# Patch stage constants on GpSimd, and the phi transposes moved into attention

**Profile.** The page is one execution under the profiler, slowest core; times in us unless marked ns, Lnnn a source line. Parts: engine busy times, 40 slices in busy tenths (PEclk is TensorE's granted clock), DMA queues, the critical chain, the costliest instruction groups (busy, mean ns, idle before and its releaser), DMA issues. The chain is left out here.

```text
span 329.0 us, 7071 instructions; the slowest of 8 cores (319.2 to 329.0 us)
## 1 busy us (share of the span) xinstructions
PE 283.4 (86%) x2728; PEld 206.4 (63%) x2728; DVE 130.5 (40%) x344; ACT 97.4 (30%) x213; POOL 39.9 (12%) x67
## 2 busy tenths in 40 slices
PE   4799599979998989899888899795888799769884
PEld 1458575855775767665576599795456465527663
DVE  6140712885445476211565367753022111102223
ACT  0200414452036560455325576441101110101100
POOL 2000103540001023100032000213011011000000
PEclk9589898975589985759999999997999799979997
DMA  7898301000000000000039999627299999996001
GB/s 115 109 175 149 51 0 52 9 2 0 2 1 0 2 3 0 0 2 2 1 115 299 331 341 336 240 83 271 75 300 324 323 335 344 324 344 231 2 2 62
DMA packets 15204, 44.06 MB, mean 134 GB/s; under 512 B 1518, under 2 KB 6812, under 8 KB 15076
## 3 DMA queue, kind: packets, MB, share of 16 engines
q1 hardware_dynamic: 14156, 41.93, 41.5%
q10 hardware_dynamic: 1016, 1.68, 3.6%
HBM read 41.91 MB, written 0.50 MB: 129 GB/s over the span
## 5 line engine op out<-in xcount | busy, mean ns | idle before, releaser
L1859 DVE COPY ex_hT<-ex_tbank 128x384 f32<-128x384 f32 x16 | 8.9, 557 | 49.6 <-PE ex_tbank L1757 49.6
L1028 DVE TENSOR_REDUCE at_mx<-at_vbank 128x1 f32<-128x326 f32 (+2 forms) x44 | 22.5, 555 | 10.7 <-PE at_vbank L679 10.7
L1841 ACT COPY ex_ys<-ex_ybank 128x192 f32<-128x192 f32 x16 | 4.3, 322 | 68.0 <-PE ex_ybank L1784 68.0
L1797 PE MATMUL ex_cbank<-ex_ys,e2s 128*128 128x193 f32 (+1 forms) x96 | 19.7, 347 | 1.1 <-ACT ex_ys L1841 1.1
L896 ACT CAST at_qT<-at_sbank 128x384 fp32r<-128x384 f32 x24 | 10.6, 491 | 27.7 <-PE at_sbank L646 27.7
L1774 PE MATMUL ex_ybank<-wt_w,ex_hT 64*32 64x192 f32 x480 | 13.5, 325 | 4.5 <-issue 3.7
L1797 PEld LDWEIGHTS ex_cbank<-ex_ys,e2s 128*128 128x128 f32 (+1 forms) x96 | 15.6, 186 | 2.3 <-issue 1.5
L337 PE MATMUL pt_bank<-pt_weff,pt_img 96*128 96x192 f32 (+1 forms) x64 | 13.7, 379 | 3.7 <-DMA pt_img<-pt_img 3.7
L1735 PE MATMUL ex_hbank<-wt_w,xsT 64*32 64x384 f32 x240 | 15.5, 501 | 1.3 <-issue 1.3
L1865 DVE COPY ex_yg<-ex_ybank 128x192 f32<-128x192 f32 x16 | 5.0, 352 | 29.2 <-PE ex_ybank L1774 29.2
L337 PEld LDWEIGHTS pt_bank<-pt_weff,pt_img 96*128 96x128 f32 (+1 forms) x64 | 13.3, 258 | 4.0 <-issue 3.9
(11 more groups left out here) (271 smaller groups left out, 584.6 us busy)
## 6 DMA issues: line engine op xcount, KB each, us to landing
wt_w<-in_L_ffn_w_dram SPq DMA_DIRECT2D x20, 1152.0 KB, 17.8
late<-in_L_ffn_w_dram SPq DMA_DIRECT2D x6, 1152.0 KB, 14.1
after_phi<-in_L_ffn_w_dram SPq DMA_DIRECT2D x4, 1152.0 KB, 18.9
all_lg<-in_L_ffn_w_dram SPq DMA_DIRECT2D x2, 1152.0 KB, 15.1
pt_img<-in_x_dram SPq DMA_DIRECT2D x6, 196.0 KB, 9.3
pt_img<-pt_img ACTq DMA_DIRECT2D x6, 195.5 KB, 5.9
pt_phi_in<-in_L_ffn_phi_dram SPq DMA_DIRECT2D x1, 768.0 KB, 16.4
pt_pw_a<-in_L_tok_proj_w_dram SPq DMA_DIRECT2D x1, 216.0 KB, 2.7
```

What stands on the lines that cost most here:

```text
L1028: dve.tensor_reduce(mx[u][:, t, h0:h0 + 2 * n - 1:2], o[:, 0:n * keys].rearrange("p (n k) -> p n k", n=n), AX.X, ALU.max).then_inc(v_freed, 1)
L1797: mm = pe.matmul(cbank[t][0:r, b * (D + 1):(b + 1) * (D + 1)], e2s[b][:, i, t * P:t * P + r], ys[:, b, i % YS, :], start=(i == 0 and b == ...
```

**Old kernel.**

| what | before |
|---|---|
| time, median of 3 runs | 335.18 us (332.03 to 337.56) |
| the profiled execution's own time | 330.54 us |
| span of its slowest core (core 2) | 329.0 us |
| spans of the 8 cores | 319.2 to 329.0 us |
| TensorE matmul busy | 283.4 us (86% of the span) |
| TensorE weight loads | 206.4 us (63%) |
| VectorE, ScalarE, GpSimd busy | 130.5, 97.4, 39.9 us |
| mean granted TensorE clock, core 2 | 0.881 |
| bytes moved by DMA | 44.06 MB, mean 134 GB/s |

**Computes.**

```python
xp = x.reshape(B, C, nH, P, nW, P).transpose(0, 1, 2, 4, 3, 5).reshape(B, C, N, P, P)
xf = jnp.fft.rfft2(xp, norm='ortho').real * freq_weight_h[:, None] * freq_weight_w[None, :]
h = concat([cls, xf.reshape(B, N, -1) @ proj_w.T + proj_b]) + position_embeddings
h = concat([h, txt], axis=1)                                # 1 + 196 + 128 = 325 tokens of 192
h = h + attention(layernorm(h), Wq, bq, ..., Wo, bo)        # 12 heads of 16, RoPE, causal
# soft mixture of experts: 64 experts of 16 slots
phi_n = phi * rsqrt(sum(phi ** 2, axis=0) + 1e-6)           # over the experts
logits = einsum('bmd,npd->bmnp', layernorm(h), phi_n)
D, C = softmax(logits, over tokens), softmax(logits, over all slots)
Xs = einsum('bmd,bmnp->bnpd', layernorm(h), D)
Ys = gelu(layernorm(Xs) * ln_g + ln_b @ w1 + b1) @ w2 + b2  # per expert
h = h + einsum('bsd,bms->bmd', Ys, C)
```

**Modification.** The identity, the two frequency selections and the two causal masks are made by GpSimd (memset and affine_select) and are no longer loaded. Each image channel has a semaphore of its own. The attention weights are loaded with two rows to a partition, one DMA each. Frequency selections run before the projection transposes, and the scaling is split between VectorE and ScalarE. The constants of the second batch are set later. The load of phi goes to the end of the queue; its transposes, squares and sums move from the patch stage into attention. Warm and fill matmuls change in number. The first-layer weight ring has 8 buffers in place of 7.

```diff
...
         w_loaded = a.sem("w_loaded")
...
-        WARM = 10
-        FILL = (8, 8, 2, 8)
-        N_PAD = 1 + 3 * B
...
+        WARM = 8
+        FILL = (4, 8, 2, 8)
+        N_PAD = 1 + 3 * B + 2
...
-                eng.dma_start(rows, xb[c]).then_inc(img_in[u], 16)
+                eng.dma_start(rows, xb[c]).then_inc(img_in[u][c], 16)
...
-            eng.wait_ge(img_in[u], 16 * C_IN)
             eng.wait_ge(padded, N_PAD)
...
+                eng.wait_ge(img_in[u][c], 16)
                 eng.dma_start(img[u][r0 + PATCH:r0 + CROWS, PATCH:PATCH + NH * IMG - PWS],
                               img[u][r0:r0 + PATCH, PATCH + PWS:PATCH + NH * IMG]).then_inc(img_shifted[u], 16)
+        def scaled(eng, part):
+            for t in ((0, 1, 4, 5), (2, 3))[part]:
+                eng.wait_ge(projT_done, 2 * (t // 2) + 2)
+                src, by = bank[t // 2][0:FR, (t % 2) * D:(t % 2) * D + D], fcol[:, t % FT:t % FT + 1]
+                if part:
+                    eng.mul(pT[:, t, :], src, by).then_inc(pT_ready, 1)
+                else:
+                    eng.tensor_scalar(pT[:, t, :], src, by, None, ALU.mult).then_inc(pT_ready, 1)
...
-            sp.dma_start(phi_in[:], phi.rearrange("n p d -> (n p) d").rearrange("(t p) d -> p t d", p=P)
-                         ).then_inc(phi_loaded, 16)
             image(sp, 1)
             for j, w in enumerate(attn_w[0::2]):
-                sp.dma_start(w_in[:, j, 0, :], w[0:P, :]).then_inc(w_loaded, 16)
-                sp.dma_start(w_in[0:DB, j, 1, :], w[P:D, :]).then_inc(w_loaded, 16)
+                sp.dma_start(w_in[:, j], w.rearrange("(p r) d -> p r d", r=2)).then_inc(w_loaded, 16)
             for j, w in enumerate(attn_w[1::2]):
                 sp.dma_start(attn["wb"][DB:DB + 1, j, :], w.rearrange("(a b) -> a b", a=1)).then_inc(attn_loaded, 16)
-            for dst, src in ((maskf[:, 0, :], c_mask), (maskf[:, 1, :], c_maskT), (attn["rope"][:], c_rope)):
-                sp.dma_start(dst, src).then_inc(attn_loaded, 16)
+            sp.dma_start(attn["rope"][:], c_rope).then_inc(attn_loaded, 16)
+            sp.dma_start(phi_in[:], phi.rearrange("n p d -> (n p) d").rearrange("(t p) d -> p t d", p=P)
+                         ).then_inc(attn["phi_loaded"], 16)
...
         def _(pool):
+            def select(out, pattern, step, base, compare, fill):
+                return pool.affine_select(out, out, pattern, compare, fill, base=base, channel_multiplier=step)
             pool.memset(zeros[:], 0.0).then_inc(zeros_set, 1)
+            pool.memset(selh[:], 1.0).then_inc(sel_ones, 1)
+            pool.memset(selw[:], 1.0).then_inc(sel_ones, 1)
+            pool.memset(ident[:], 1.0).then_inc(ident_ones, 1)
+            pool.wait_ge(sel_ones, 2)
+            select(selh[:], [[1, NF]], -KW, 0, ALU.is_ge, 0.0).then_inc(selh_low, 1)
+            select(selw[:], [[0, PATCH], [1, KW]], -1, 0, ALU.is_equal, 0.0).then_inc(sel_set, 1)
+            pool.wait_ge(selh_low, 1)
+            select(selh[:], [[-1, NF]], KW, KW - 1, ALU.is_ge, 0.0).then_inc(sel_set, 1)
+            pool.wait_ge(ident_ones, 1)
+            select(ident[:], [[-1, P]], 1, 0, ALU.is_equal, 0.0).then_inc(ident_set, 1)
             pool.memset(first[:], 0.0).then_inc(half_set, 1)
...
             pool.memset(half[:], -0.5).then_inc(padded, 1)
+            pool.memset(attn["mask"][:], 0.0).then_inc(mask_zero, 1)
             for u in range(B):
...
+            pool.wait_ge(mask_zero, 1)
+            select(attn["mask"][:, 0, :], [[-1, P]], 1, 0, ALU.is_ge, MASKED).then_inc(padded, 1)
+            select(attn["mask"][:, 1, :], [[1, P]], -1, 0, ALU.is_ge, MASKED).then_inc(padded, 1)
             pool.wait_ge(padded, N_PAD)
...
         def _(act):
-            for dst, src in ((fhc[:], fh.rearrange("(a b) -> a b", b=1)), (fwc[:], fw.rearrange("(a b) -> a b", b=1)),
-                             (selh[:], c_selh), (selw[:], c_selw)):
+            for dst, src in ((fhc[:], fh.rearrange("(a b) -> a b", b=1)), (fwc[:], fw.rearrange("(a b) -> a b", b=1))):
                 act.dma_start(dst, src).then_inc(freq_in, 16)
-            act.dma_start(ident[:], c_ident).then_inc(ident_in, 16)
             for dst, src in ((brow[:], proj_b.rearrange("(a b) -> a b", a=1)), (clsr[:], cls_token[0]),
...
                 act.dma_start(dst, src).then_inc(pos_in, 16)
-            act.wait_ge(ident_in, 16)
+            act.wait_ge(ident_set, 1)
             act.copy(attn["identb"][:], ident[:]).then_inc(attn_ready, 1)
...
+            act.wait_ge(fcol_done, 1)
+            scaled(act, 1)
             for u in range(B):
...
-            act.wait_ge(phi_mm, ST)
-            for k, (b0, r) in enumerate(((4, P), (6, DB))):
-                for j in range(2):
-                    act.activation(sq[0:r, k, 512 * j:512 * j + 512], bank[b0 + j][0:r, :], ACT.Square
-                                   ).then_inc(phi_squared, 1)
-                    act.copy(phiT[0:r, k, 512 * j:512 * j + 512], bank[b0 + j][0:r, :]).then_inc(phi_copied, 1)
             for j in range(4):
...
-            act.copy(attn["mask"][:], maskf[:]).then_inc(attn_ready, 1)
...
                 pe.matmul(bank[7][:, 0:512], zeros[:, 0:P], zeros[:], start=True, stop=True)
-            pe.wait_ge(ident_in, 16)
+            pe.wait_ge(sel_set, 2)
+            pe.wait_ge(freq_in, 32)
+            for t in range(FT):
+                pe.matmul(bank[3][0:FR, t:t + 1], selh[:, FR * t:FR * t + FR], fhc[:], start=True, stop=True)
+                pe.matmul(bank[3][0:FR, FT + t:FT + t + 1], selw[:, FR * t:FR * t + FR], fwc[:],
+                          start=True, stop=True).then_inc(fsel_done, 1)
+            pe.wait_ge(ident_set, 1)
             pe.wait_ge(proj_in, 32)
...
-            pe.wait_ge(freq_in, 64)
-            for t in range(FT):
-                pe.matmul(bank[3][0:FR, t:t + 1], selh[:, FR * t:FR * t + FR], fhc[:], start=True, stop=True)
-                pe.matmul(bank[3][0:FR, FT + t:FT + t + 1], selw[:, FR * t:FR * t + FR], fwc[:],
-                          start=True, stop=True).then_inc(fsel_done, 1)
             keep_clock_bf16(pe, bank[7], zeros, FILL[0])
...
             for u in range(B):
-                pe.wait_ge(img_in[u], 16 * C_IN)
+                for c in range(C_IN):
+                    pe.wait_ge(img_in[u][c], 16)
                 pe.wait_ge(img_shifted[u], 16 * C_IN)
...
-                if u == 0:
-                    pe.wait_ge(phi_loaded, 16)
-                    for t in range(ST):
-                        c = slice((t % 4) * P, (t % 4) * P + P)
-                        pe.transpose(by_parity(bank[4 + t // 4][:, c]), phi_in[:, t, 0:P], ident[:])
-                        pe.transpose(by_parity(bank[6 + t // 4][0:DB, c]), phi_in[:, t, P:D], ident[:]).then_inc(phi_mm, 1)
...
             pe.wait_ge(w_loaded, 16 * N_W)
...
             for j in range(4):
                 o = bank[4 + j]
-                pe.transpose(o[:, 0:P], w_in[:, j, 0, 0:P], ident[:])
-                pe.transpose(o[:, P:D], w_in[0:DB, j, 1, 0:P], ident[0:DB, 0:DB])
-                pe.transpose(o[0:DB, D:D + P], w_in[:, j, 0, P:D], ident[:])
-                pe.transpose(o[0:DB, D + P:2 * D], w_in[0:DB, j, 1, P:D], ident[0:DB, 0:DB]).then_inc(wT_mm, 1)
+                for r in range(2):
+                    pe.transpose(o[:, r:D:2], w_in[:, j, r, 0:P], ident[0:WP, 0:WP])
+                    mm = pe.transpose(o[0:DB, D + r:2 * D:2], w_in[:, j, r, P:D], ident[0:WP, 0:WP])
+                mm.then_inc(wT_mm, 1)
             keep_clock_bf16(pe, bank[0], zeros, FILL[3])
...
-            for u in range(B):
+            def constants(u):
...
+            constants(0)
             dve.wait_ge(fsel_done, FT)
...
             dve.wait_ge(fcol_done, 1)
-            for t in range(C_IN * FT):
-                dve.wait_ge(projT_done, 2 * (t // 2) + 2)
-                dve.tensor_scalar(pT[:, t, :], bank[t // 2][0:FR, (t % 2) * D:(t % 2) * D + D],
-                                  fcol[:, t % FT:t % FT + 1], None, ALU.mult).then_inc(pT_ready, 1)
+            scaled(dve, 0)
             for p in range(PWS):
...
                                       ).then_inc(posb_ready, 1)
+            constants(1)
...
                     normalize(u)
-                    dve.wait_ge(phi_squared, 4)
-                    for k, r in enumerate((P, DB)):
-                        dve.tensor_reduce(pn[0:r, k, :], sq[0:r, k, :].rearrange("d (n p) -> d p n", n=N_EXP),
-                                          AX.X, ALU.add).then_inc(pn_ready, 1)
-                    dve.wait_ge(pn_ready, 2)
-                    for k, r in enumerate((P, DB)):
-                        dve.tensor_scalar(pn[0:r, k, :], pn[0:r, k, :], PHI_EPS, None, ALU.add).then_inc(phi_summed, 1)
...
-        WARM_FIRST, WARM_AGAIN = 12, 6
...
+        WARM_FIRST, WARM_AGAIN = 10, 6
...
+            duplicates(1, 1)
             parts = (P, DB)
+            pool.wait_ge(phi_summed, 2)
             for k, r in enumerate(parts):
...
```

(129 more changed lines are left out.)

21 lines of the change are left out of this document (1 added, 20 removed).

**Forecast.** TensorE was taken as busy almost throughout the kernel's front, so patch-stage savings count only where it waits or works less. Terms 8.8 - 1 - 1 + 2.5 + 1 gave about 10 us: likeliest 325 us, range 318.5 to 331.5.

**Outcome.** The kernel now needs 3.5% less time.

| what | before | after |
|---|---|---|
| time, median (4 runs each) | 333.61 us (330.18 to 337.56) | 323.65 us (318.55 to 326.21) |
| ratio, with its 95% interval | 1 | 0.965 (0.9553 to 0.9747) |
| the profiled execution: time, span of its slowest core | 330.54, 329.0 us | 318.55, 316.8 us |
| mean span of its eight cores | 324.3 us | 314.8 us |
| TensorE matmul busy, slowest core | 283.4 us | 273.4 us |

A forecast was written before the change was run, and what follows sets the result against it.

The forecast's parts named there:

- The term for this, 2.5 us: Attention: VectorE's normalization falls from 5.07 to near 1 us with GpSimd's phi scaling moved later; some 2.5 us reaches TensorE.
- The patch stage's 8.8 us: Patch stage: ends about 8.8 us earlier through earlier transposes, less fill, split scaling, a shorter image wait and phi transposes leaving.
- The early steps: Patch-stage front: transposes start near 6.5 us, about 3.4 gained; selections ahead, half the fill and split scaling bring 2.5 more.
- the wait for the second image: Patch stage: TensorE's 3.69 us wait should mostly go, about 3 us, with the phi load moved last.
- 2 us were allowed for that: Patch stage: earlier starts may expose the first image's shifted copy, giving 2 us back.
- The danger named for the other side: Embedding and first attention: TensorE stays at lower clock, GpSimd's selections late, gain given back at 334 us; slower 0.05.
- The phi transposes and passes in attention: Attention: returning transposes cost about 1 us net of warm-up matmuls; eight phi passes on ScalarE delay 1 us.
- The eighth weight buffer: Experts: the eighth first-layer buffer may save 1 us.

**Why the prediction held, and which of its terms did not.**

The forecast was 325 us with a gain of 10; measured were 323.65 us and a gain of 10.0 (ratio 0.965, 0.9553 to 0.9747). The sum was right because two wrong terms cancelled: the patch stage gave 3.9 us where 8.8 were forecast, and moving the scaling of phi gave 5.9 (2.3 and 3.6, told below) where 2.5 were. That the number came out so close is luck.

**The main cause.** GpSimd's scaling of phi no longer runs beside VectorE's normalization of the second batch. Before, that normalization took 5.07 us, TensorE waited 1.61 us for the maxima behind it, and its granted clock then stood at 0.50 from 70 to 92 us. Now it takes 0.95 us, TensorE doesn't wait there, and on the slowest core the half clock lasts from 74 to 80 us; two of the eight cores keep the full clock. The kernel before, with nothing but this scaling moved behind GpSimd's later copies, had a mean core span of 318.5 against 324.6 us, 6.1 lower; the whole change brings it to 313.4, 11.2 lower. Its time fell by only 3 us (330.08 against 333.07; ratio 0.9903, 0.9819 to 0.9987); in the execution that was profiled one core of eight met the slow clock all the same. With extra GpSimd multiplications of that size put back to back beside the normalization of the changed kernel, the 5.06 us, the wait (1.89 us) and the 20 us of half clock came back and the mean span was 321.1. That run leaves the rest of the change in place, and its mean span is still 3.6 us below that of the kernel before. Over eight traces the long slow stretch came on 16 of 16 cores with a wait of 1.6 to 1.9 us, and on 4 of 40 without a wait at that place. The Trainium skill, "GPSIMD Engine Reference", Specifications, says that GpSimd's SBUF interfaces are shared with VectorE, with contention for VectorE instructions in a 2-port mode or with two SBUF inputs. The traces agree: beside GpSimd the normalization (SBUF only) went from 0.95 to 5.06 us and a rotation sum of two SBUF operands from 0.56 to 1.25 and 1.53, while the rotation's product with an operand in PSUM stayed at 0.54.

**The term for this, 2.5 us, was too small by more than half.** The normalization's own size was forecast rightly (5.07 to about 1 us), and so was the part of it that reaches TensorE directly: from the first stack transpose to the first maxima the slowest core took 4.56 us before and 2.31 after, 2.3 us less. What the term left out is what follows, TensorE's wait and the clock behind it: from the first maxima to the complete first batch's the median core took 18.6 us before and takes 15.0 now, another 3.6. With extra multiplications that had a gap between them the normalization took 3.07 us, TensorE did not wait there, and the mean span was no longer (311.8 us).

**The patch stage's 8.8 us came out as 3.9** (median of the cores; attention begins at 49.3 us, before at 53.1). The early steps went better than forecast: the transposes start at 5.93 us (forecast 6.5, before 9.89), and weff, the embedding matrix, at 9.78 instead of 18.07, 8.3 us sooner where 5.9 were forecast. Then two things were left out. weff and the fill behind it run at half clock on six of eight cores, 10.46 and 3.59 us instead of 5.53 and 1.90, so the first image gains 0.7 us on the slowest. And the wait for the second image, which was to go, grew from 3.69 to 5.23 us: the load of phi was taken from in front of that image and put beside its last shifted copy. With that load held until the copies had landed the second image started at 34.12 us instead of 37.28, attention began at 44.5 us, 8.7 before the kernel before's (median; 6.9 by the mean of the cores), and the mean span was 310.1, some 2 to 3 us lower; with a longer fill besides, weff took 5.40 us and the mean span was 310.6. Nor did weff matter in the changed kernel itself: on the two cores where it took 5.40 and 6.18 us, TensorE waited 6.2 and 6.3 us for the first image (2 us were allowed for that), and their second image started at 37.2 and 38.4 us. So the arrival of the images, not the slow weff, is what ate the term. The Trainium skill, "DMA: Bandwidth & Descriptors", Queues, rings and completion order, says that each DMA engine alternates between the queues it has work for; the traces agree as far as they show it, in that phi landed 10.9 us after its issue beside the copies and 6.3 us after it without them.

**The danger named for the other side** was a low clock through embedding and first attention, with the gain given back at 334 us. Its first half happened (0.50 from 9.8 to 25.8 us on the slowest core) and cost little, being hidden by the wait for the images; in attention the clock was better than before, not worse.

**The small terms.** The phi transposes and passes in attention were put at 2 us; from TensorE's first matmul in attention to the first stack transpose the slowest core went from 11.94 to 12.27 us, so they fit into idle time and the place of the warm-up matmuls that went. The eighth weight buffer, put at 1 us, shows no gain: from first expert matmul to first store the median core takes 93.3 us, 91.9 before. And the last fill of the patch stage, not in the sum, takes 1.89 us on every core; before, two cores, the slowest among them, took 3.5.

**Open.** Why the clock fell early on four of forty cores without a wait of TensorE for VectorE, and why it fell behind a wait of 0.40 us on some cores and not on others, was not found. The runs that alter the two kernels were timed on two chips, each with the kernel before beside it (mean span 324.6 us on one, 324.7 on the other); on which the changed kernel itself was timed is not recorded, and its mean span of 313.4 us rests on two executions, 2.8 us apart. The extra multiplications are work of their own: made earlier, beside the rotation, they cost almost as much (mean span 319.8 us) through another wait of TensorE, 0.95 us. So what is shown is a wait in that stretch, and the scaling's old place as the one that made it, rather than a price of the normalization alone.

**What to carry to other kernels.**

Before pricing a slow VectorE instruction, look at what GpSimd does in the same microseconds, and then at what TensorE does behind it: a wait of under 2 us was followed by 20 us at half clock, and the two cost more (3.6 us) than the slow instruction did directly (2.3). When work is moved out of a stage's way, ask which transfer sets that stage's end and what the moved one will now run beside; here a single wait on the load that nobody needed yet brought the second image 3 us sooner. And a gain in front of a stage's limiting arrival is only as large as the arrival allows.

**What the runs showed of the hardware.**

- VectorE stood behind whole GpSimd instructions: three normalizations took 0.95 us alone, 3.07 us beside two multiplications with a gap between them, and 5.06 us beside the same two back to back (4.71 us). In the kernel before two of the three took 2.42 us each, beside GpSimd multiplications of 2.38, and the third 0.37. GpSimd lost little or nothing: 4.72 us beside them, 4.67 in its later place.
- A TensorE that the trace shows busy all the time can stay at half clock: 16 us in weff and the fill behind it (0.50 from 9.8 to 25.8 us), and some 20 us in the attention maxima (0.50 from 72 to 92 us in the kernel before). With phi's load held, weff took 10.46 us on five of eight cores behind four fill matmuls, and 5.40 to 5.48 us on all eight behind twelve. On those five cores the clock column shows 1.00 in weff, though its matmuls took as long as at 0.50 in the changed kernel: at the start of an execution a low clock is read from the durations, not from the column alone.
- affine_select on GpSimd took 0.28 us for the 128x128 identity and 0.29 to 0.45 us for the selections.
